# Eight tokens first at the start, later combining slots, extra products for the clock, a last output in halves

## The chip, the cores and the metric

The kernel runs on one core of one Trainium2 chip. The metric is the device time of one execution in microseconds (us); lower is better. Engines are named as in the profile: PE (TensorE, matrix products), PEld (its weight loads), DVE (VectorE), ACT (ScalarE), POOL (GpSimd), SP (SyncE, which issues most of the transfers). Each of them works through a list of instructions of its own, in order, and semaphores make one wait for another.

## What is computed

The input x has 8 sequences of 256 tokens with 256 features. Four layers follow one another, each added to its own input: an LSTM, a simple recurrent layer (RNN), a mixture of experts (MoE), and a second LSTM.

```python
x = x + lstm(x, cond, L0_Wx, L0_Wh, L0_b)      # 256 steps, one after the other
x = x + rnn(x, cond, L1_Wx, L1_Wh, L1_b)       # h = tanh(x @ Wx + b + h @ Wh)
x = x + moe(x, cond, ...)                      # below
x = x + lstm(x, cond, L3_Wx, L3_Wh, L3_b)

def step(h, c, xz_t):                          # one step of an LSTM
    ai, af, ao, ag = split(xz_t + h @ Wh, 4)
    c = sigmoid(af) * c + sigmoid(ai) * tanh(ag)
    h = sigmoid(ao) * tanh(c)

def moe(x, cond):
    w = renormalised_top_2(softmax(logits(means of spans of x, cond)))
    y = sum over 4 experts e of w[:, e] * mask[e] * (gelu(x @ ew1[e] + eb1[e]) @ ew2[e] + eb2[e])
    return y + gelu(x @ sw1 + sb1) @ sw2 + sb2          # the shared part
```

The mask switches expert 1 off for the middle third of the tokens and expert 2 off for the first third. The hidden width of an expert is 1024.

## The kernel before

Tokens are cut into 8 **blocks** of 32 steps (`BLOCK`); a block has 32 x 8 = 256 columns, with features on the partitions in two halves of 128. The place of a step in its block is its **slot**, 0 to 31.

The program is one stretch of **units**. Units 0 to 256 are the steps of the first LSTM (the RNN follows two steps behind), 257 and 258 are the middle (gating, the second LSTM's start), and from unit 259 (`SECOND`) on come the 256 steps of the second LSTM. In each step PE makes the 32 small products `z_half<-h,wh` (16 columns each, fp16), DVE sums their parts (`zs`, L1350), ACT takes the tanh of the gates (`cell<-zs`, L1051), DVE makes `prod`, `cell` and `o_scaled`, ACT `tanh_c`, and DVE `h_seq` and `h` (L1373, L1374, L1378), all twice, once for each half of the features. Then the next step's `z_half` can start. While DVE and ACT do this, PE makes other products that the step's list holds behind its `z_half`: in the first LSTM **early products** (the first LSTM's own inputs `x @ Wx` and the RNN's, block by block) up to unit 56 and then **expert products**, which go on far into the second LSTM. A planner at the top of the program places them with a room for each unit, counted in halves of 128 columns; a whole product has 256 columns, and a matrix of fp32 costs two records in the trace for each product.

Since PE works in order, whatever stands behind one step's `z_half` must be done before the next step's `z_half`. Nearly all PE products are recorded at one line, that of the helper `mm` (L656), so they are told apart by their tiles.

Names the change touches:
- `max_row`, `max_spread`, `first_h_product`, `keep_warm`, `transposes`, `x_product`: PE's work before step 1. The 16 products of block 0 (four `fill`s of four) are made in the four banks `z_half`, taken by ACT or DVE into `xz`, and `lay` (ACT, L1072) puts eight steps of `xz` into the bank in which `z_half` accumulates.
- `take_fill` (ACT, L1153 to L1159) takes early products out of their bank; `bulk`, `down` and `up` are the three banks they use in turn. The first expert products are made in `up` and `down` too.
- `first_h3` (PE, `bulk<-vec,wx`, four products of 8 columns) prepares the second LSTM's initial state in some units of the first.
- The `zeros` products (128x512, two records each) clear the four `z_half` banks in the middle.
- `combine` (DVE, L526 to L532): in the second LSTM's block n it builds the MoE output of block n + 1 one operation per step, from slot `COMBINE_SLOT` on. `COMBINE_OPS` is the number of operations: for blocks 1 to 7 they are 7, 9, 7, 7, 9, 9, 9. The last is always the shared part (`x<-x,w`, L526).
- The second LSTM's input products for block n + 1 (`bulk<-x,wx`, `z_rnn<-x,wx`) are made two at a time in slots 20 to 27 (`PRODUCTS_SLOT_3`). Ahead of the first stands a wait on `x2_op` for all of the block's combining operations.
- `take_x3` (DVE, L1798) adds the LSTM's output to its input in slots 19 and 31; `out_transposes` (PE, L995), `take_out` (ACT, L1254) and `store` (SP, L629) bring the block out.

```python
PRODUCTS_SLOT_3 = 20
COMBINE_SLOT = 10
...
if slot == PRODUCTS_SLOT_3:
    pe.wait_ge(rest_act, FILLS)
    pe.wait_ge(x2_op, combined_before(n + 2))
...
if 0 <= slot - COMBINE_SLOT < COMBINE_OPS[n + 1]:
    combine(dve, n + 1, slot - COMBINE_SLOT)
```

Of the kernel before, what the change touches and what calls it, by code (L numbers as in the profile page):

```python
# [37 lines left out]
P = 128  # L38
# [14 lines left out]
LOAD_SLOT = 7  # L53
LOAD_SHARED_SLOT = 12
COMBINE_SLOT = 10
# [16 lines left out]
def cond_residual_kernel(nc, x, cond_1024, L0_Wx, L0_Wh, L0_b, L1_Wx, L1_Wh, L1_b, gate_w, gate_b, time_w, time_b,  # L72
# [81 lines left out]
    left = [room(u) for u in range(UNITS)]  # L154
# [15 lines left out]
    xT_unit[1] = -3  # L170

    def place_early(n, fill):
# [14 lines left out]
        for r in range(2 * HALVES):  # L187
            fill_unit[n, fill] = place(2, ("fill", n, fill, r))
# [4 lines left out]

    for n in range(1, BLOCKS):
# [7 lines left out]
    def act_filled(n, fill):  # L202

        return fill // 2 + 1 if n == 0 else EARLY_FILLS * (n - 1) + fill + 4

    def dve_filled(fill):
        return fill // 2 + 1
# [35 lines left out]
    for n in range(len(RUNS)):  # L243
# [5 lines left out]
               for c in range(1, BLOCKS) for e, slot in ((0, LOAD_SLOT - 1), (E, LOAD_SHARED_SLOT)))  # L249
# [5 lines left out]
                + 1.6 * (0 <= u - L3_STEP - 15 < GATES) for u in range(UNITS)]  # L255
    lays_in = [[] for _ in range(UNITS)]
    for o in range(2 * OCTETS):
# [4 lines left out]
        for m in range(HALVES):  # L262
            window = list(range(first + LAID * (i - 1) + 1, first + LAID * i - 1))
            if o == OCTETS + 1:
# [20 lines left out]
    with ExitStack() as ctx:  # L285
# [93 lines left out]
        x3 = rnn_xz[:, 0].rearrange("p t h b -> p (t h b)").rearrange("p (h b t) -> p h b t", h=HALVES, b=B)  # L379
        out_rows = rnn_xz[:, 1].rearrange("p t h b -> p (t h b)").rearrange("p (j d) -> p j d", j=XTILES)  # L380
# [155 lines left out]
        def _(sp):  # L536
# [94 lines left out]


# [5 lines left out]
            for s in range(T):  # L638
                n, slot = divmod(s, BLOCK)
                if slot == 6 and n > 0:  # L640
                    store(n - 1)
                if slot == LOAD_SLOT and n + 1 < BLOCKS:
# [4 lines left out]
            store(BLOCKS - 1)  # L647
# [6 lines left out]
        def _(pe):  # L654
# [18 lines left out]
            def x_product(bank, fill, r, rhs, done, first=True):  # L673
# [4 lines left out]
                last = mm(tb(bank[:, j * TOK:(j + 1) * TOK]), wx[:, k, c:c + P], rhs[:, :, k, :],  # L678
# [28 lines left out]
            def first_h_product(fill):  # L707


                for j in range(2):  # L710
                    c = gate_column(2 * (fill % 2) + j, fill // 2)
                    for k in range(HALVES):
                        mm(start_banks[fill][:, j * TOK:j * TOK + B], wh[:, k, c:c + P], cond_T()[:, k],
                           j == k == 0, False)
# [63 lines left out]

            def expert_products(u):
                here = products_in[u]  # L780
                for n in here:
# [10 lines left out]
                    if kind == "up":  # L792
                        if first:
# [13 lines left out]
                    else:  # L807
                        if first:
                            pe.wait_ge(hid_ready, q + 1)
                            if g == 0 and run > 0:  # L810
# [14 lines left out]

            def keep_warm():
# [10 lines left out]
            keep_warm()  # L837
            first_h_product(1)
            keep_warm()
            first_h_product(2)  # L840
            max_row(0)
            transposes(0, up_ps)
            first_h_product(3)
            max_spread(0)
# [5 lines left out]
            for fill in range(FILLS):  # L850
                for r in range(2 * HALVES):
                    x_product(start_banks[fill], fill, r, x1[:, 0:BLOCK], fill_ps, False)
                if fill == 1:
                    pe.wait_ge(vec_ready, 2)
                    max_row(1)
                    transposes(1, up_ps)
                if fill == 2:
                    max_spread(1)
# [3 lines left out]

            pe.wait_ge(xT_ready, 2 * HALVES)
            for n in range(2):
                mm(up_ps[:, 0:TOK], ones[:], wh[:, 0, 0:TOK], True, True)
            pe.wait_ge(wh_split, 1)

            def early_products(u):
                for kind, n, fill, r in early_in[u]:
                    item = EARLY_NO[n, fill]  # L870
                    if r == 0 and item >= EARLY_BANKS:
# [4 lines left out]
                        else:  # L876
                            pe.wait_ge(act_fill, act_filled(n_b, fill_b))
                    elif r == 0 and item == 0:
                        pe.wait_ge(act_fill, act_filled(0, RNN_FILL))
                    if kind == "x":  # L880
# [7 lines left out]
                    else:  # L888
                        x_product(early_bank(n, fill), fill, r, tokens, fill_ps)
# [23 lines left out]

            for s in range(T + RNN_LAG):
# [5 lines left out]
                if r is not None:  # L920
                    if r[2] == 0:
                        mm(up_ps[:, 0:TOK], ones[:], wh[:, 0, 0:TOK], True, True)
                        pe.wait_ge(w1_split, 1)
# [930 lines left out]
```

## Time and profile before

| what | value |
|---|---|
| three runs | 1340.65, 1341.12, 1342.78 us (median 1341.12) |
| profiled execution | 1340.59 us, of which the span of the trace is 1338.8 us |
| PE busy | 1252.3 us (94%) |
| DVE busy | 1101.9 us (82%) |
| ACT busy | 743.4 us (56%) |
| mean granted clock of PE | 0.942 of full speed |

Busy shares are averages over the whole span. A record starts when its instruction starts on the engine; records of PE overlap, since a product's end lies after the start of the next one. A granted clock of 1.00 is 2.4 GHz, 0.50 is 1.2 GHz. Idle time in brackets at the end of a row is the time that the engine stood still just before it, with the instruction that ended it.

### The profile page before, as it was taken

What the parts mean: (1) busy time and instruction counts of PE and PEld (TensorE: products, weight loads), DVE (VectorE), ACT (ScalarE), POOL (GpSimd) and SP (SyncE); (2) the same over time, 40 slices, a digit from 0 to 9 for tenths busy, and PEclk for the clock granted to TensorE, in tenths of its full rate; (3) what the DMA queues carried; (4) which work ended last, traced back from release to release, by engine and by line L of the source; (5) the groups of instructions that cost most, each with busy time, mean ns of one, the idle gap of its engine ahead of it and who ended that gap; (6) DMA issues with size and microseconds to landing.
All of it is one profiled execution on the core that took longest, in us unless ns stands there. A gap on an engine that the chain in (4) does not pass through costs nothing.

```text
span 1338.8 us, 57736 instructions
## 1 busy us (share of the span) xinstructions
PE 1252.3 (94%) x23011; PEld 1097.2 (82%) x23011; DVE 1101.9 (82%) x8252; ACT 743.4 (56%) x2920; POOL 0.6 (0%) x6
## 2 busy tenths in 40 slices
PE   9999999999999999999999999999999999986433
PEld 8888888888988898988888888888888888875432
DVE  5888878888888888888878878888887888878775
ACT  4766655656665666664646455554645555553442
POOL 0000000000000000000000000000000000000000
PEclk8999989999999999998999999999999999995555
DMA  5364110010100101010020010100101010020000
GB/s 167 115 213 159 66 66 11 11 55 14 50 11 11 50 19 50 11 43 10 11 96 18 11 64 12 42 18 11 57 11 49 26 36 32 11 65 3 10 3 9
DMA packets 28603, 57.76 MB, mean 43 GB/s; under 512 B 3161, under 2 KB 12973, under 8 KB 27565
## 3 DMA queue, kind: packets, MB, share of 16 engines
q1 hardware_dynamic: 28180, 54.03, 12.1%
q8 instruction: 180, 2.95, 0.9%
q14 instruction: 91, 0.74, 0.2%
q10 hardware_dynamic: 152, 0.04, 0.0%
HBM read 34.67 MB, written 19.40 MB: 40 GB/s over the span
## 4 chain that ended last, share of the span: by engine, by line
PE 78%; DVE 15%; ACT 3%; issue 1%; DVEq 0%; ACTq 0%
PE z_half L656 29%; PE up L656 19%; PE down L656 19%; PE z_rnn L656 7%; PE bulk L656 4%; DVE prod L1356 2%; DVE cell L1362 2%; ACT cell L1051 2%; DVE zs L1350 2%; DVE h_seq L1373 2%; DVE h L1378 2%; DVE o_scaled L1367 1%; DVE h L1374 1%; ACT z_half L1072 1%; DVE rnn_zs L1406 0%
## 5 line engine op out<-in xcount | busy, mean ns | idle before, releaser
L656 PEld LDWEIGHTS z_half<-h,wh 128*128 128x128 f16 x16320 | 450.4, 97 | 175.0 <-DVE h L1378 152.2
L656 PE MATMUL z_half<-h,wh 128*128 128x16 f16 x16320 | 492.0, 170 | 75.5 <-DVE h L1378 73.4
L1051 ACT ACTIVATE cell<-zs 128x32 f32<-128x32 f32 x1020 | 215.6, 230 | 362.1 <-DVE zs L1350 361.1
L656 PE MATMUL up<-x,up_w 128*128 128x256 f32 (+1 forms) x1362 | 320.1, 360 | 0.2 <-ACT hid L1115 0.2
L656 PE MATMUL down<-hid,down_w 128*128 128x256 f32 (+1 forms) x1344 | 316.8, 361 | 0.2 <-ACT y L1105 0.2
L1350 DVE TENSOR_REDUCE zs<-z_half 128x32 f32<-128x64 f32 x1020 | 212.9, 224 | 121.1 <-PE z_half L656 115.0
L1087 ACT ACTIVATE tanh_c<-cell 128x8 f32<-128x8 f32 x1024 | 214.3, 209 | 167.6 <-DVE cell L1362 127.7
L656 PEld LDWEIGHTS up<-x,up_w 128*128 128x128 f32 x1362 | 232.3, 191 | 21.7 <-ACT hid L1115 0.4
L656 PEld LDWEIGHTS down<-hid,down_w 128*128 128x128 f32 x1344 | 228.9, 191 | 21.1 <-issue 0.2
L1356 DVE SCALAR_TENSOR_TENSOR prod<-cell 128x16 f32<-128x16 f32 x1024 | 176.1, 172 | 54.1 <-ACT cell L1051 7.0
L1378 DVE TENSOR_TENSOR h<-h_seq,h 128x8 f16<-128x8 f32 x1024 | 170.5, 167 | 26.7
L1362 DVE SCALAR_TENSOR_TENSOR cell<-prod 128x8 f32<-128x8 f32 x1024 | 170.7, 167 | 0.0
L1367 DVE TENSOR_SCALAR o_scaled<-cell 128x8 f32<-128x8 f32 x1024 | 169.0, 165 | 0.0
L1373 DVE TENSOR_TENSOR h_seq<-o_scaled,tanh_c 128x8 f32<-128x8 f32 x1024 | 167.5, 164 | 0.0
L1374 DVE TENSOR_TENSOR h<-o_scaled,tanh_c 128x8 f16<-128x8 f32 x1024 | 163.3, 159 | 0.0
L1115 ACT ACTIVATE hid<-up,vec 128x256 f32<-128x256 f32 x288 | 118.6, 462 | 1.9 <-PE up L656 1.9
L656 PE MATMUL z_rnn<-rnn_h,w 128*128 128x16 f16 x2040 | 88.3, 169 | 0.0
L1072 ACT ACTIVATE z_half<-xz,lay_scale 128x512 f32<-128x512 f32 x128 | 85.9, 674 | 1.2 <-DVE xz L1424 1.0
L1093 ACT ACTIVATE rnn_h<-rnn_zs 128x16 f32<-128x16 f32 x256 | 55.4, 216 | 34.3 <-DVE rnn_zs L1406 3.4
L656 PEld LDWEIGHTS z_rnn<-rnn_h,w 128*128 128x128 f16 x2040 | 69.4, 96 | 0.0
L656 PE MATMUL bulk<-x,wx 128*128 128x256 f32 (+1 forms) x240 | 67.1, 405 | 0.3 <-DVE x L1767 0.3
L1417 DVE SCALAR_TENSOR_TENSOR rnn_h<-rnn_h 128x16 f16<-128x16 f32 x255 | 44.8, 176 | 8.7
(191 smaller groups left out, 699.6 us busy)
## 6 DMA issues: line engine op xcount, KB each, us to landing
expert_out<-y SPq DMA_DIRECT2D x36, 256.0 KB, 2.0
wh<-expert_out SPq DMA_DIRECT2D x28, 256.0 KB, 5.9
x_products<-y SPq DMA_DIRECT2D x12, 512.0 KB, 3.2
xz<-x_products SPq DMA_DIRECT2D x6, 1024.0 KB, 5.0
up_w<-in_L_cond_ew_dram SPq DMA_DIRECT2D x4, 1024.0 KB, 8.5
down_w<-in_L_cond_ew_dram SPq DMA_DIRECT2D x4, 1024.0 KB, 9.6
x_rows<-in_x_dram SPq DMA_DIRECT2D x16, 128.0 KB
wx<-in_L_cond_Wx_dram SPq DMA_DIRECT2D x2, 1024.0 KB, 7.5
```

The source lines that it names most:

```text
L656: return nc.tensor.matmul(out_ap, lhsT, rhs, start=start, stop=stop, skip_group_check=True)
L1051: nc.scalar.activation(cell[:, m, 1:1 + GATES].rearrange("p g b -> p (g b)"), zs[:, m].rearrange("p g b -> p (g b)"), ACT.Tanh, scale=gate ...
L1072: nc.scalar.activation(z_banks[o % 2][m][:].rearrange("p (c a b) -> p c a b", a=PARTS, b=B), source[:, :, None, :].to_broadcast([P, LAID * ...
L1087: nc.scalar.activation(tanh_c[:, m], cell[:, m, 0], ACT.Tanh, scale=0.5).then_inc(cell_tanh, 1)
L1115: last = nc.scalar.activation(hid[:, q % 4, j * TOK:(j + 1) * TOK], up_ps[:, j * TOK:(j + 1) * TOK], ACT.Gelu_apprx_tanh, bias=bias)
L1350: nc.vector.reduce_sum(zs[:, m], z_of(step, m).rearrange("p g a b -> p g b a"), AX_X).then_inc(zs_ready, 1)
L1356: nc.vector.scalar_tensor_tensor(prod[:, m], cell[:, m, 2:4], 1.0, cell[:, m, 0:2], ALU.add, ALU.mult).then_inc(prod_ready, 1)
L1362: nc.vector.scalar_tensor_tensor(cell[:, m, 0], prod[:, m, 0], 0.5, prod[:, m, 1], ALU.mult, ALU.add).then_inc(cell_ready, 1)
L1367: nc.vector.tensor_scalar(o_scaled[:, m], cell[:, m, GATES], 1.0, H_SCALE / 2, ALU.add, ALU.mult)
L1373: nc.vector.tensor_tensor(h_seq[:, slot, m], o_scaled[:, m], tanh_c[:, m], ALU.mult).then_inc(h_parts, 1)
L1374: nc.vector.tensor_tensor(h16[:, step % LAID, m, 0], o_scaled[:, m], tanh_c[:, m], ALU.mult).then_inc(h_parts, 1)
L1378: nc.vector.tensor_tensor(h16[:, step % LAID, m, 1], h_seq[:, slot, m], h16[:, step % LAID, m, 0], ALU.subtract).then_inc(h_ready, 1)
```

## The change

The change moves work in five parts of the program.

1. **Start.** Block 0's input products are made for its first eight tokens only (64 columns) before step 1, and for the other 24 (192 columns) in units 1 to 4, in the three early banks. The `zeros` products are made in the four `z_half` banks ahead of them, and the `keep_warm` products are doubled at two places. The search for the largest RNN weight and the split of the RNN's weights move later on DVE and ACT (into steps 0 and 1). The early products end at unit 60 in place of 56, and everything that the planner places behind them moves.
2. **Hand-over and trail.** `fill_gap` makes products that nothing reads: up to three in units 60 to 63, and three in each unit behind the last expert product (from unit 466, step 207 of the second LSTM, to the end). The first expert products wait until ACT has taken the last early products out of `up` and `down`.
3. **`first_h3` and middle.** The units with `first_h3` get one half-product more. The `zeros` products of the middle move behind the `logits` products.
4. **Slots.** `COMBINE_SLOT` goes from 10 to 12, `LOAD_SLOT` from 7 to 8, `LOAD_SHARED_SLOT` from 12 to 15; `PRODUCTS_SLOT_3` stays at 20.
5. **End.** The last block's output goes out in two halves of 16 steps, one transfer each, the first half at slot 20 of the last block.

```diff
-LOAD_SLOT = 7
-LOAD_SHARED_SLOT = 12
-COMBINE_SLOT = 10
+LOAD_SLOT = 8
+LOAD_SHARED_SLOT = 15
+COMBINE_SLOT = 12
...
-            return 2 * (u % LAID == RNN_LAG) + (u % LAID == RNN_LAG + 4) + 2 * (first_h3_at(u) is not None)
+            return 2 * (u % LAID == RNN_LAG) + (u % LAID == RNN_LAG + 4) + (first_h3_at(u) is not None)
...
-    left = [room(u) for u in range(UNITS)]
+    left = [room(u) + {1: 1.5, 2: 0.5}.get(u, 0) for u in range(UNITS)]
...
+            def write_zeros(fill):
...
+                mm(start_banks[fill][:].rearrange("p (n c) -> p n c", c=P), zeros[:],
+                   zeros[:, None, :].to_broadcast([P, 4, P]), True, True)
...
+            def fill_gap(u):
+                if u == EARLY_END - 1:
+                    pe.wait_ge(expert_dma[0], 32)
+                    pe.wait_ge(act_fill, act_filled(*LAST_BULK))
+                if EARLY_END - 1 <= u <= EARLY_END + 2:
+                    for i in range((ROOM_FIRST - len(products_in[u]) - 2 * len(early_in[u])) // 2):
+                        mm(bulk0[:, 0:TOK], ones[:], up_w[:, 0, 0, 0:TOK], True, True)
+                if LAST_UNIT < u < UNITS - 1:
+                    for i in range(3):
+                        mm(up_ps[:, 0:TOK], ones[:], up_w[:, 0, 0, 0:TOK], True, True)
...
                             if q >= 1:
                                 pe.wait_ge(hid_ready, q)
+                            else:
+                                pe.wait_ge(act_fill, act_taken(*LAST_UP))
...
+            def last_transpose(half, k, bank):
+
+                pe.wait_ge(x3_ready, 2 * BLOCKS - 1 + half * (k + 1))
+                nc.tensor.transpose(bank[:, half * D + k * P:half * D + (k + 1) * P],
+                                    x3_last[:, half, k].rearrange("p b t -> p (b t)"), ident[:]).then_inc(out_ps, 1)
...
+            def store_last(half):
+                t = (BLOCKS - 1) * BLOCK + half * HALF_BLOCK
+                sp.wait_ge(out_ready, BLOCKS + 2 * half)
+                sp.dma_start(out[:, t:t + HALF_BLOCK, :], out_rows[:, half, :]).then_inc(stored, 16)
```

The first place is DVE in slots 19 and 20 of the second LSTM's block 1, where the MoE output of block 2 is built with nine operations. Names: `x<-x,rnn_h` is the last weighted expert, `rnn_xz<-h_seq,x` is `take_x3`, `x<-x,w` the shared part; `h` and `zs` belong to the LSTM's step. Before, the end of slot 17 and what follows:

```order
L1378 TENSOR_TENSOR h<-h_seq,h 128x8 [waits h_parts]
L532 TENSOR_TENSOR x<-x,rnn_h 128x512 [waits x2_op]
L1350 TENSOR_REDUCE zs<-z_half_0 128x32 [waits z_ready] x2
...
L1378 TENSOR_TENSOR h<-h_seq,h 128x8 [waits h_parts]
L526 TENSOR_TENSOR x<-x,w 128x512 [waits x2_op,y_loaded4]
L1350 TENSOR_REDUCE zs<-z_half_0 128x32 [waits z_ready] x2
...
L1798 SCALAR_TENSOR_TENSOR rnn_xz<-h_seq,x 128x8x16 [waits h_parts,out_ps]
L1798 SCALAR_TENSOR_TENSOR rnn_xz<-h_seq,x 128x8x16
L1350 TENSOR_REDUCE zs<-z_half_0 128x32 [waits z_ready] x2
```

Of the change, the end of slot 19 and what follows (between `zs` and `h` stand the step's other operations in both):

```order
L1476 TENSOR_TENSOR h<-h_seq,h 128x8 [waits h_parts]
L543 TENSOR_TENSOR x<-x,rnn_h 128x512 [waits x2_op]
L1898 SCALAR_TENSOR_TENSOR rnn_xz<-h_seq,x 128x8x16 [waits h_parts,out_ps]
L1898 SCALAR_TENSOR_TENSOR rnn_xz<-h_seq,x 128x8x16
L1448 TENSOR_REDUCE zs<-z_half_0 128x32 [waits z_ready] x2
...
L1472 TENSOR_TENSOR h<-o_scaled,tanh_c 128x8
L1476 TENSOR_TENSOR h<-h_seq,h 128x8 [waits h_parts]
L537 TENSOR_TENSOR x<-x,w 128x512 [waits x2_op,y_loaded4]
L1448 TENSOR_REDUCE zs<-z_half_0 128x32 [waits z_ready] x2
```

The two last combining operations moved from slots 17 and 18 to slots 19 and 20: the first now stands ahead of `take_x3` in one step, the second behind the `h` of slot 20.

The second place is PE in slot 20 of the second LSTM's block 6 (unit 471), where the expert products have ended. Before:

```order
L656 MATMUL z_half_0<-h,wh 128x16 [waits h_ready]
L656 MATMUL z_half_0<-h,wh 128x16 x15
L656 MATMUL bulk<-x,wx 128x256 [waits out_ready,x2_op,rest_act]
L656 MATMUL bulk<-x,wx 128x256
L656 MATMUL z_half_0<-h,wh 128x16 [waits h_ready]
```

Of the change:

```order
L674 MATMUL up<-up_w,ones 128x256 x3
L674 MATMUL z_half_0<-h,wh 128x16 [waits h_ready]
L674 MATMUL z_half_0<-h,wh 128x16 x15
L674 MATMUL z_half_0<-h,wh 128x16 [waits h_ready]
L674 MATMUL z_half_0<-h,wh 128x16 x15
L674 MATMUL bulk<-x,wx 128x256 [waits out_ready,x2_op,rest_act]
L674 MATMUL bulk<-x,wx 128x256
L674 MATMUL up<-up_w,ones 128x256 x3
L674 MATMUL z_half_0<-h,wh 128x16 [waits h_ready]
```

The wait on `x2_op` stands where it stood, between one step's `z_half` and the next one's, and three products of `fill_gap` follow each step's work. In blocks 1, 4 and 5 the same wait is followed by expert products.

The third place is PE at the hand-over, units 60 and 61 of the change (`up<-x,w` is the last early product, `up<-x,up_w` the first expert product, `z_rnn` the RNN's):

```order
L674 MATMUL up<-x,w 128x256
L674 MATMUL bulk<-up_w,ones 128x256 [waits act_fill,expert_dma0]
L674 MATMUL bulk<-up_w,ones 128x256
L674 MATMUL z_half_1<-h,wh 128x16 [waits h_ready]
...
L674 MATMUL z_rnn<-rnn_h,w_16 128x16 [waits rnn_h_ready]
L674 MATMUL z_rnn<-rnn_h,w_16 128x16 x7
L674 MATMUL up<-x,up_w 128x256 [waits act_fill,expert_dma0,x1_ready]
L674 MATMUL up<-x,up_w 128x256 x2
L674 MATMUL z_half_1<-h,wh 128x16 [waits h_ready]
```

Before, the row `up<-x,up_w` waits for `expert_dma0` and `x1_ready` alone, and no unit has the products `bulk<-up_w,ones`; the wait for `act_fill`, ACT's taking of the last early product, is new.

## Rows read from the trace of the kernel before

**Rows 1.** The page: the chain that ended last, share of the span by engine.

```profile
PE 78%; DVE 15%; ACT 3%; issue 1%; DVEq 0%; ACTq 0%
```

**Rows 2.** Windows: length, busy time of each engine (instructions), then PEclk, DMA, GB/s.

```profile
10.00:20.00 10.00, 10.00 (x38) 8.84 (x37) 3.80 (x13) 4.42 (x8) 0.00 (x0) 0.51 0.29 78
...
170.00:180.00 10.00, 8.26 (x189) 7.16 (x190) 8.49 (x71) 6.33 (x26) 0.00 (x0) 0.87 0.15 57
...
610.00:620.00 10.00, 9.57 (x157) 8.24 (x156) 7.89 (x62) 4.45 (x20) 0.00 (x0) 0.72 0.01 2
...
1200.00:1210.00 10.00, 3.99 (x131) 3.66 (x128) 9.37 (x61) 3.41 (x16) 0.00 (x0) 0.57 0.18 55
```

**Rows 3.** Timeline, slot 20 of block 1, PE: start, length, engine, line, tiles, count.

```profile
822.61 0.96 PE L656 MATMUL z_half<-h,wh 128*128 128x16 f16 x32
823.42 1.11 PE L656 MATMUL bulk<-x,wx 128*128 128x256 f32 x4
825.08 0.96 PE L656 MATMUL z_half<-h,wh 128*128 128x16 f16 x32
```

**Rows 4.** Timeline, slots 18 to 20 of block 1, DVE.

```profile
820.34 0.69 DVE L526 TENSOR_TENSOR x<-x,w 128x512 f32<-128x512 f32 x1
...
822.83 0.67 DVE L1798 SCALAR_TENSOR_TENSOR rnn_xz<-h_seq,x 128x128 f32<-128x128 f32 x2
...
823.41 0.42 DVE L1350 TENSOR_REDUCE zs<-z_half 128x32 f32<-128x64 f32 x2
...
825.21 0.17 DVE L1378 TENSOR_TENSOR h<-h_seq,h 128x8 f16<-128x8 f32 x1
```

**Rows 5.** Timeline, PE and ACT around the first expert products.

```profile
170.16 0.96 PE L656 MATMUL z_half<-h,wh 128*128 128x16 f16 x32 [0.57 <-DVE h L1378]
...
172.62 0.82 ACT L1153 ACTIVATE y<-down,vec 128x256 f32<-128x256 f32 x2
...
177.57 1.02 PE L656 MATMUL z_half<-h,wh 128*128 128x16 f16 x32 [1.31 <-DVE h L1378]
...
181.58 1.05 PE L656 MATMUL z_half<-h,wh 128*128 128x16 f16 x32
...
184.85 0.95 PE L656 MATMUL z_half<-h,wh 128*128 128x16 f16 x32
```

**Rows 6.** Timeline, PE, first and last step around `first_h3`, and three products.

```profile
600.62 0.96 PE L656 MATMUL z_half<-h,wh 128*128 128x16 f16 x32
...
626.14 1.54 PE L656 MATMUL down<-hid,down_w 128*128 128x256 f32 x6
627.60 0.96 PE L656 MATMUL z_half<-h,wh 128*128 128x16 f16 x32
```

**Rows 7.** Timeline, the start: PE, ACT, DVE; the last row is from the middle.

```profile
15.04 6.38 PE L656 MATMUL z_half<-x,wx 128*128 128x256 f32 x16
...
27.38 0.35 ACT L1044 ACTIVATE cell<-xz 128x32 f32<-128x32 f32 x2
...
30.21 0.35 DVE L1350 TENSOR_REDUCE zs<-z_half 128x32 f32<-128x64 f32 x2
...
689.84 3.76 PE L656 MATMUL z_half<-x,wx 128*128 128x64 f32 x32 [0.16 <-DVE x L1767]
```

**Rows 8.** Timeline, PE in the middle.

```profile
683.50 0.59 PE L656 MATMUL z_half<-zeros 128*128 128x512 f16 x2
```

**Rows 9.** Timeline, PE, two steps of the second LSTM behind its last expert product.

```profile
1201.58 1.02 PE L656 MATMUL z_half<-h,wh 128*128 128x16 f16 x32 [1.52 <-DVE h L1378]
...
1328.37 1.02 PE L656 MATMUL z_half<-h,wh 128*128 128x16 f16 x32 [1.50 <-DVE h L1378]
```

**Rows 10.** Timeline, the end: DVE, ACT, SP.

```profile
1331.10 0.65 DVE L1798 SCALAR_TENSOR_TENSOR rnn_xz<-h_seq,x 128x128 f32<-128x128 f32 x2
...
1332.96 0.59 ACT L1254 COPY rnn_xz<-bulk 128x512 f32<-128x512 f32 x1 [2.32 <-PE bulk L995]
1333.57 1.11 SPq L629 DMA_DIRECT2D out_dram<-rnn_xz  x2
```

More of the change, by code:

```diff
@@ L187, in place_early @@
         for r in range(2 * HALVES):
-            fill_unit[n, fill] = place(2, ("fill", n, fill, r))
+            fill_unit[n, fill] = place(1.5 if n == 0 else 2, ("fill", n, fill, r))
         at = fill_unit[n, fill] + 1
@@ L192, in place_early @@
         free_from.append(at + 1)
+    for fill in range(FILLS):
+        place_early(0, fill)
     for n in range(1, BLOCKS):
@@ L641, in _ @@
                     store(n - 1)
+                if slot == HALF_BLOCK + 6 and n == BLOCKS - 1:
+                    store_last(0)
                 if slot == LOAD_SLOT and n + 1 < BLOCKS:
@@ L671, in transposes, with x_product @@
                 last.then_inc(xT_ps, 1)
-            def x_product(bank, fill, r, rhs, done, first=True):
+            def x_product(bank, fill, r, rhs, done, first=True, a=0, b_=BLOCK):
                 j, k = r // HALVES, r % HALVES
@@ L1197, in _, with split_rnn_high @@
             lstm_cell(0)
-            lay(0, 1)
+            for m in range(HALVES):
+                lay(0, m)
             for j in range(2):
                 take_fill(0, RNN_FILL, j)
-            load_scale(rnn_scale, 1)
+            def split_rnn_high(which):
+                act.wait_ge(scales_ready, 2)
+                nc.scalar.activation(w1_16[:, 0, which], w1[:, which], ACT.Identity, scale=up_scale[:, 1:2]
+                                     ).then_inc(first_high, 1)
             for s in range(T + RNN_LAG):
@@ L1206, in _ @@
                     lstm_cell(s)
+                if s == 1:
+                    split_rnn_high(0)
+                    split_rnn_high(1)
+                if s == 2:
+                    load_scale(rnn_scale, 1)
+                    for k in range(HALVES):
+                        take_xT(1, k, up_ps)
                 if s == T - 1:
@@ L1211, in _ @@
                     rnn_step(*r)
+                for fill in act_fills[s]:
+                    take_fill(*fill)
                 if s < T:
@@ L1254, in take_out, with take_last @@
                 nc.scalar.copy(out_rows[:].rearrange("p j d -> p (j d)"), bulk0[:]).then_inc(out_ready, 1)
+            def take_last(half):
+                act.wait_ge(out_ps, BLOCKS + 1 + half)
+                if half == 0:
+                    act.wait_ge(stored, 16 * XTILES * (BLOCKS - 1))
+                width = D if half == 0 else P
+                nc.scalar.copy(out_rows[:, half, 0:width], bulk0[:, half * D:half * D + width]).then_inc(out_ready, 1)
             act.wait_ge(mid_act, FILLS - 1)
@@ L1801, in take_x3, with take_x3_last @@
                 last.then_inc(x3_ready, 1)
+            def take_x3_last(half):
+                a, b_ = half * HALF_BLOCK, (half + 1) * HALF_BLOCK
+                if half == 0:
+                    dve.wait_ge(out_ps, BLOCKS - 1)
+                    dve.wait_ge(x2_op, combined_before(BLOCKS))
+                dve.wait_ge(h_parts, PARTS * HALVES * (2 * T - BLOCK + b_))
+                for m in range(HALVES):
+                    last = nc.vector.scalar_tensor_tensor(
+                        x3_last[:, half, m], h_seq[:, a:b_, m, :].rearrange("p t b -> p b t"), 1 / H_SCALE,
+                        x2[:, (BLOCKS - 1) % 2, a:b_, m, :].rearrange("p t b -> p b t"), ALU.mult, ALU.add)
+                    if half == 1 or m == HALVES - 1:
+                        last.then_inc(x3_ready, 1)
             for s in range(T):
```

180 lines of the change are left out of this document (107 added, 73 removed).

## Prediction

> **What bounds the kernel now.** I read the chain of waits first: PE holds 78% of it and DVE 15% [rows 1]. That is no proof that PE is too slow, because the chain runs through each step's `z_half` into DVE, ACT and back. So I took the steps from the timeline. In slots 19 and 20 of block 1 `z_half` starts at 822.61 and again at 825.08, 2.47 us later [rows 3], and between them PE is never idle: its products of one step (1.66 us from 823.42) just fit behind the recurrence. 2.47 us is the floor; the second LSTM's steps run at it wherever PE's list is not longer. DVE has room too, but little: in slot 19 `take_x3` (0.67 us from 822.83) ends where `zs` starts at 823.41 [rows 4], so one operation of that size behind `h` is just hidden and a second is not.
>
> Then the windows, for PE's clock. Its mean over the span is 0.942; it is low (0.51, 0.87, 0.72, 0.57) in the windows at 10, 170, 610 and 1200 us [rows 2]. What the low clock costs differs: at 177 it follows an idle 1.31 us and two steps take 4.01 and 3.27 us (z at 177.57, 181.58, 184.85) [rows 5], 2.3 us over the floor. From 1201.58 to 1328.37 fifty steps take 126.79 us [rows 9], only 3.3 over 50 x 2.47, because PE has almost nothing to do there.
>
> **Slots 19 and 20 (the largest term).** Four of the seven blocks (2, 5, 6 and 7) have nine combining operations. From slot 10 they end in slot 18; from slot 12 they end in slot 20, and PE's input products of slot 20 wait for all of them. Up to now the shared operation is done at 821.03 (820.34 + 0.69) and PE's product starts at 823.42, 2.4 us later, without a wait. Two steps later the operation stands behind the last `h` of slot 20, which starts at 825.21 [rows 4]. `take_x3` started 0.6 us before the `zs` and about 0.1 us behind such an `h`, so I put it at 825.3 and its end at 826.0. PE has nothing else in its list: it stands still from 823.42 to 826.0, and the 1.66 us of slot 20 still have to run before the next `z_half`, which is ready to start at 825.08. So it starts at 827.66: 2.6 us a block. Queued behind the wait are that block's `z_half` and so the whole recurrence. In slot 19 the eighth operation (0.68 us, of the kind of 820.34) now stands ahead of `take_x3`; with the hidden room used up by one, 0.65 us are lost. 4 x (2.6 + 0.65) = **+13.0**. Bounds: 4 x 2.4 if DVE hides the pair in slot 19 and starts a little earlier, 4 x 3.5 if the semaphores add to it: +9.6 to +14.
>
> The Trainium skill, TensorE: Matmul & The Clock Gate, section "Step-by-step: what each phase is for", says that only weight loads are pulled ahead and that "The MATMULs themselves stay in program order". By that rule the ready `z_half` cannot pass the waiting product; no row here shows a ready product behind a waiting one, and without the rule the 2.6 us would vanish.
>
> **Clock after those waits.** In these 2.6 us PE has done 0.8 us of `z_half`. The nearest row is the fall at 177, behind an idle 1.31 us and a short step; its price was 2.3 us. Two products a step and expert products follow here, as there. I take one and a half falls of four: **+3.5**. Bounds 0 and 4 x 2.3 = 9.
>
> **Start.** The 16 products of 256 columns (6.38 us for the first eight at the low clock, about half that for the other eight at the full one) become 16 of 64 columns; that form takes 3.76 us in the middle [rows 7]. So 6.4 + 3.2 - 3.8 = 5.8 us leave PE's work ahead of the first gates, which come at about 21.6 in place of 27.38; the split of `Wh`, moved ahead of the RNN's weight search, is done by then. The RNN's first products still stand ahead of step 1's `z_half` and take some 0.7 of it back: `zs` of step 1 at 25.1 in place of 30.21, a gain of 5.1. Given back: DVE's RNN split in step 1 (about 1.0), ACT's RNN rows and the second block's copies in step 2 (about 0.7), `lay` in step 6 (0.2). Net -3.2 with the clock up. PE waits about 1.5 us for the second weight search in the middle of this, with little work on either side; a fall would cost 4 to 6 of the gain. Even odds: **-1.5**, bounds -5 and +2.5.
>
> **Hand-over.** The two slow steps at 177 come from an idle PE, and the products of `fill_gap` fill it: -2.3. But the first expert product now waits for ACT to take the last early one out of `up`. ACT did such a taking in the step that began at 170.16 from 172.62 to 173.44 [rows 5], behind gates, cell and the RNN's tanh: 3.28 us into the step. Then three products (626.14 to 627.60 [rows 6], 1.46 us) follow: the next `z_half` comes at 4.74 in place of 2.47, +2.3. The idle PE is 2.3 us long, and I count half a fall: **+1.2**, bounds -2.3 and +2.6.
>
> **`first_h3` steps.** From 600.62 to 627.60 nine steps take 26.98 us [rows 6], 4.75 over the floor, part of it at the low clock. One half-product more for each keeps PE busy; each step then takes about 2.7 us of PE's time at full clock (0.82 for `z_half`, 0.3 for the RNN, 0.45 for `first_h3`, 1.2 for five halves). Eight such steps are 2.2 over the floor: **-2.5**, bounds -3.5 and +1.
>
> **Middle.** Two of the four `zeros` (0.59 us for two records [rows 8]) leave the RNN's last step: **-0.5**, bounds -0.7 and 0.
>
> **Trail.** Three products that nothing reads cost nothing in a plain step (1.46 us fits into 1.66), and with the clock up the 3.3 us over the floor vanish. But in slots 20 to 27 of block 6 they come on top of two input products: five products. Between three (1.46) and three and a half (1.66) lie 0.4 us for one; five are 2.27, with 0.82 of `z_half` 3.1 us a step, 0.6 over the floor, eight times: 4.9. Units 465 and 466 have almost no product yet, so I expect the clock to be low as `fill_gap` begins: 1.5. 4.9 + 1.5 - 3.3 = **+3**, bounds -1 and +6.
>
> **End.** After the last `h` came `take_x3` (0.65 us from 1331.10), four transposes, one copy of 0.59 and two issues in 1.11 [rows 10]. With half the work ahead of the last step, one `take_x3` and a transpose lie in front of a copy of half the width, ACT and DVE each take a part, and one issue is left: 0.55 from the issue, 1.2 from the rest: **-1.8**, bounds -2.5 and -1.
>
> **Sum.** 13.0 + 3.5 - 1.5 + 1.2 - 2.5 - 0.5 + 3 - 1.8 = +14.4. The profiled execution was 1340.59, 0.5 below the median of the runs; on it the sum gives 1355.0, and I predict 1355 us.
>
> **Rivals.**
> *The clock falls after every wait in slot 20.* For it: the waits are longer than the idle time at 177. Four falls in place of one and a half: +5.7, 1361 us.
> *The clock stays up everywhere.* No fall after the waits (-3.5), at the start (-1.7) or at the hand-over (-1.2), and the trail at 0 (-3): 1345.6 us, still slower, since the waits remain. Against it: PE's idle time grows where PE waits for DVE and ACT.
> *The wait in slot 20 does not bind (not slower).* If DVE finished the shared operation before PE is through `z_half` at 823.4, the 13.0 and the 3.5 would be gone: 1338.5 us. It decides once slots 19 and 20 cost less than 1.2 us a block (the other terms give -2.1, and +2.7 is a change that can be told). Against it: the order puts the operation behind slot 20's `h`.
> *`z_half` passes the waiting product.* Then only 0.65 a block is left: 1355 - 10.4 - 3.5 = 1341 us. The order of PE's list speaks against it: the product stands ahead of `z_half`.
>
> **How the numbers follow.** Forecast (1349 to 1360 us) 0.63; falls after every wait 0.15; clock up everywhere 0.12; the two with no wait 0.10. The measurement tells about 0.2% (2.7 us) from no change. Only the last two end below 1343.8: faster 0.06, same 0.05, slower 0.89. The range reaches from below the case with the clock up to just above the case with four falls: 1344 to 1362.
>
> **What would show it.** In the trace of the change: in block 1, near 825, PE idle for some 2.6 us in front of `bulk<-x,wx`, released by DVE's shared operation, and a step of 5 us; the same in blocks 4, 5 and 6, and none in blocks 0, 2 and 3. At the hand-over one step of 4.7 us, PE released by ACT. Steps near 3.1 us in slots 20 to 27 of block 6. `zs` of step 1 near 25 us, or near 30 if the clock fell. I am wrong if PE's idle time in slot 20 is under 1 us, or if the steps between these places no longer run at 2.47 us.

## The result, and the profile after

The changed kernel takes 1355.45 us (median of four runs, 1352.34 to 1357.04); the kernel before takes 1340.88 beside it. The ratio is 1.0135, with an interval of 1.0106 to 1.0164: slower, by about 14.6 us. The forecast was 1355, a sum of +14.4.

The profiled execution is the longest of the four, 1357.04 us with a span of 1355.2. I cut both traces at the start of the same `zs` and took the floor of 2.47 us for each step from both, so that the difference can be put to places ("over the floor" is the time of the steps above 2.47 us each):

| stretch | before, us | after, us | difference | forecast |
|---|---|---|---|---|
| `zs` of step 1 | 30.21 | 27.01 | -3.20 | |
| steps 1 to 33, over the floor | 1.39 | 3.55 | +2.16 | start in all -1.5 |
| steps 57 to 65 (hand-over) | 2.47 | 3.97 | +1.50 | +1.2 |
| steps 225 to 255 (`first_h3` and after) | 8.43 | 5.24 | -3.19 | -2.5 |
| middle, last `zs` to first `zs` | 17.87 | 19.15 | +1.28 | -0.5 |
| blocks 1, 4, 5 and slots 19, 20 of block 6 | 0.79 | 20.81 | +20.02 | +16.5 |
| rest of steps 193 to 255 (trail) | 3.21 | 5.75 | +2.54 | +3 |
| end, last `zs` to end of span | 9.59 | 6.34 | -3.25 | -1.8 |

The stretches left out (steps 33 to 57, 65 to 225, blocks 0, 2 and 3) give -1.5, and the whole is +16.4, as the two executions differ.

The largest line is the wait in slot 20. The timeline of PE in slot 20 of block 1 of the changed kernel, which answers to [rows 3]:

```profile
820.01 0.96 PE L674 MATMUL z_half<-h,wh 128*128 128x16 f16 x32
824.06 1.92 PE L674 MATMUL bulk<-x,wx 128*128 128x256 f32 x4 [3.09 <-issue]
825.77 1.49 PE L674 MATMUL up<-x,up_w 128*128 128x256 f32 x4
827.05 1.02 PE L674 MATMUL z_half<-h,wh 128*128 128x16 f16 x32
```

and DVE in slots 19 and 20, which answers to [rows 4]:

```profile
820.23 0.68 DVE L543 TENSOR_TENSOR x<-x,rnn_h 128x512 f32<-128x512 f32 x1
820.83 0.65 DVE L1898 SCALAR_TENSOR_TENSOR rnn_xz<-h_seq,x 128x128 f32<-128x128 f32 x2
821.39 0.35 DVE L1448 TENSOR_REDUCE zs<-z_half 128x32 f32<-128x64 f32 x2
...
823.19 0.17 DVE L1476 TENSOR_TENSOR h<-h_seq,h 128x8 f16<-128x8 f32 x1
823.27 0.69 DVE L537 TENSOR_TENSOR x<-x,w 128x512 f32<-128x512 f32 x1
```

The shared operation ends at 823.27 + 0.69 = 823.96 and PE's product starts at 824.06. The profile writes "issue" where the releaser should stand, but DVE's end 0.1 us before points to it, and e3 below names it. The order of DVE's list makes the operation late, not its load: it starts right behind slot 20's last `h`, and the load that it also waits for was issued at 806.04 and landed 3.3 us later. That `h` is done at 823.36, so the next `z_half` has all its inputs from there on; it starts at 827.05, behind the waiting products. The two pieces of slot 19 are there too: the eighth operation and `take_x3` end at 821.48, while `z_half` had been started at 820.01 and `zs` would be due 0.8 us later. The waits of PE for "issue" over the whole span of the changed kernel (total, times, longest):

```profile
PE bulk L674 <- issue: 12.4, 4, 3.1
```

Four waits of 3.1 us: blocks 1, 4, 5 and 6. Blocks 0, 2 and 3 have none. What stands behind each wait ran slower than at the full clock: 1.28 us from 825.77 to 827.05 for expert products of 256 and 128 columns, and 0.71 for the same two forms one step later (828.87 to 829.58). The windows of the changed kernel that answer to [rows 2], with the one around 825 (busy time by engine, then PEclk, DMA, GB/s):

```profile
10.00:20.00 10.00, 8.75 (x64) 8.13 (x64) 5.31 (x16) 4.69 (x12) 0.00 (x0) 0.93 0.60 185
20.00:30.00 10.00, 9.85 (x99) 8.87 (x98) 5.56 (x38) 4.87 (x14) 0.00 (x0) 0.73 0.75 246
...
180.00:190.00 10.00, 7.73 (x110) 6.36 (x106) 5.43 (x46) 3.74 (x17) 0.00 (x0) 0.83 0.08 28
...
610.00:620.00 10.00, 9.94 (x185) 9.06 (x184) 9.02 (x72) 5.36 (x23) 0.00 (x0) 1.00 0.01 2
...
820.00:830.00 10.00, 6.91 (x98) 5.86 (x98) 5.49 (x35) 1.97 (x9) 0.00 (x0) 0.83 0.01 2
...
1200.00:1210.00 10.00, 10.00 (x162) 8.74 (x161) 7.34 (x58) 5.40 (x22) 0.00 (x0) 1.00 0.29 101
```

The clock is at 1.00 at 610 and at 1200, where it was low before, and low at 825, behind the wait. The mean over the span rose from 0.942 to 0.984, and the kernel is slower all the same: before, most of the low clock lay in the last 137 us (1201.5 on), where PE has little work.

The hand-over, PE and ACT of the changed kernel, which answers to [rows 5]:

```profile
179.74 0.34 PE L674 MATMUL z_rnn<-rnn_h,w 128*128 128x16 f16 x8
182.36 2.78 PE L674 MATMUL up<-x,up_w 128*128 128x256 f32 x6 [2.27 <-ACT y L1228]
184.93 1.05 PE L674 MATMUL z_half<-h,wh 128*128 128x16 f16 x32
...
181.39 0.82 ACT L1228 ACTIVATE y<-up,vec 128x256 f32<-128x256 f32 x2
```

PE stands still for 2.27 us until ACT has taken the last early product, as forecast; then the clock falls at 182.5, and the three products take 2.57 us in place of 1.46. In slot 21 of block 6 of the changed kernel five products lie in one step, which answers to no row of before:

```profile
1240.99 1.11 PE L674 MATMUL bulk<-x,wx 128*128 128x256 f32 x4
1241.93 1.46 PE L674 MATMUL up<-up_w,ones 128*128 128x256 f32 x6
1243.23 0.95 PE L674 MATMUL z_half<-h,wh 128*128 128x16 f16 x32
...
1246.28 0.95 PE L674 MATMUL z_half<-h,wh 128*128 128x16 f16 x32
```

These steps take 3.05 us, 0.58 over the floor. The end of the changed kernel, which answers to [rows 10]:

```profile
1350.72 0.65 DVE L1911 SCALAR_TENSOR_TENSOR rnn_xz<-h_seq,x 128x128 f32<-128x128 f32 x2
1351.14 0.33 PE L1062 MATMUL bulk<-ident,rnn_xz 128*128 128x128 f32 x1 [2.15 <-DVE rnn_xz L1911]
...
1351.51 0.27 ACT L1343 COPY rnn_xz<-bulk 128x128 f32<-128x128 f32 x1 [1.25 <-PE bulk L1062]
1351.80 0.29 DVE L1944 COPY rnn_xz<-z_rnn 128x128 f32<-128x128 f32 x1 [0.42 <-PE z_rnn L1062]
1352.11 0.61 SPq L646 DMA_DIRECT2D out_dram<-rnn_xz  x1
```

From `take_x3` to the first issue it is 1.39 us in place of 2.47, and from there to the end of the span 3.1 in place of 5.2.

### The profile page after: what moved, and what is told of

It reads as the page before. It is cut to its first block, busy times and chain, and to the rows that moved or that the text cites. A ratio compares the mean times of both kernels' runs of the same rounds, so it can differ in the third digit from the quotient of the medians.

```text
span 1355.2 us, 58418 instructions
## 1 busy us (share of the span) xinstructions
PE 1317.8 (97%) x23345; PEld 1149.0 (85%) x23345; DVE 1098.5 (81%) x8252; ACT 743.8 (55%) x2931; POOL 0.5 (0%) x6
## 4 chain that ended last, share of the span: by engine, by line
PE 84%; DVE 11%; ACT 2%; issue 2%; DMA 0%; SPq 0%; POOL 0%; ACTq 0%; DVEq 0%; POOLq 0%
PE z_half L674 30%; PE up L674 22%; PE down L674 20%; PE z_rnn L674 7%; PE bulk L674 5%; DVE prod L1454 2%; DVE cell L1460 2%; ACT cell L1121 2%; DVE zs L1448 1%; DVE h_seq L1471 1%; DVE h L1476 1%; DVE o_scaled L1465 1%; DVE h L1472 1%; DMA x_rows<-in_x_dram 0%; DVE rnn_zs L1504 0%
## 5 line engine op out<-in xcount | busy, mean ns | idle before, releaser
L674 PEld LDWEIGHTS down<-hid,down_w 128*128 128x128 f32 x1362 | 231.9, 191 | 21.5
L674 PE MATMUL up<-up_w,ones 128*128 128x256 f32 x288 | 76.5, 403 | 0.0
L674 PEld LDWEIGHTS up<-up_w,ones 128*128 128x128 f32 x288 | 53.6, 197 | 6.2
```

Of the source, the lines that this page charges most:

```text
L674: return nc.tensor.matmul(out_ap, lhsT, rhs, start=start, stop=stop, skip_group_check=True)
```

## The experiments

Kernels that were timed together shared a chip and the runs of the kernel before; its medians were 1336.25 (the first four), 1336.36 (the next four) and 1335.03 (the last three). The changed kernel itself was not timed beside them. Its 1355.45 is 14.6 us above the 1340.88 that it was timed beside and 19 above these medians, and e4 and e6 below, whose times stay at or above that of the changed kernel, are 19.7 and 21.8 us above theirs. So totals of different sets can be compared to some 5 us only; where less is at stake, the steps in the traces decide. "Over the floor" is worked out as in the table above, from the starts of `zs` in the profiled execution.

**e1_before_slots: the slot numbers alone, in the kernel before.**

```diff
-LOAD_SLOT = 7
-LOAD_SHARED_SLOT = 12
-COMBINE_SLOT = 10
+LOAD_SLOT = 8
+LOAD_SHARED_SLOT = 15
+COMBINE_SLOT = 12
```

> The kernel before with the three slot numbers of the change alone (load 8, shared load 15, combining 12). Theory (the wait of slot 20): four of seven blocks lose 3.2 to 5.5 us in slots 19 and 20, so 1354 to 1362 us; the trace shows PE idle for about 3 us ahead of the first product of slot 20 in blocks 1, 4, 5 and 6, and nothing there in blocks 0, 2 and 3. Rival (the change's loss sits in the start, the hand-over and the trail): at most 1345 us.

Measured: 1352.49 us, ratio 1.012 (1.0081 to 1.0159), 16 us more; the time lies 1.5 us below the range of the theory and far above that of the rival. PE's waits in its trace (total, times, longest):

```profile
PE bulk L656 <- issue: 12.3, 4, 3.1
```

The steps of slot 19 are 3.05 us, those of slot 20 are 6.66, 5.34, 6.57 and 5.38. Three numbers alone bring a loss of the size of the whole change's; the rival falls.

**e2_after_combine11: the changed kernel with combining one slot earlier.**

```diff
-LOAD_SHARED_SLOT = 15
-COMBINE_SLOT = 12
+LOAD_SHARED_SLOT = 14
+COMBINE_SLOT = 11
```

> The changed kernel with combining from slot 11 and the shared load at 14. Theory: the last operation of nine falls in slot 19, before PE's product of slot 20, so the four waits go (3.6 to 5.5 us each by the trace of the change, 17 in all) and only some 0.6 us a block in slot 19 stay: 1336 to 1341 us. Rival (the loss sits elsewhere): within 3 us of the changed kernel, 1352 to 1358 us.

Measured: 1341.11 us (10 runs), ratio 1.0035 (1.002 to 1.0049). The waits are gone but for one of 0.4 us in block 1, and blocks 1, 4 and 5 are 1.1, 0.7 and 0.8 over the floor in place of 4.4 to 5.7. The time lies at the upper edge of what the theory gave, and the kernel is still slower than before by 5 us. Half of that is slot 19 (2.5 us in blocks 1, 4, 5 and slots 19 and 20 of block 6, against before); the rest of the change loses the other half on balance (0.2 to 4 us by the interval).

**e3_after_filled_wait: the wait kept, with PE busy in it.**

```diff
+                        if COMBINE_OPS[n + 1] == 9:
+                            for i in range(5):
+                                mm(bulk[0][:, 0:TOK], ones[:], up_w[:, 0, 0, 0:TOK], True, True)
                         pe.wait_ge(x2_op, combined_before(n + 2))
```

> The changed kernel with five products that nothing reads ahead of the wait on the combining operations in slot 20 of blocks 1, 4, 5 and 6; the wait itself stays. Theory (the wait costs 2.6 us, what lies above that is the clock that falls in it): steps of 5.1 us in slot 20 in place of 6.1 to 7.9, the granted clock stays at 1.00 there, 1346 to 1351 us. Rival (the excess over 2.6 us is a late release by DVE): slot 20 stays at 6 us and more and the time at 1352 to 1358 us.

Measured: 1352.54 us, 1.5 us above the theory's range and inside the rival's; the steps decide, and they are the theory's. Slot 20 takes 5.03, 5.04, 5.04 and 5.67 us in place of 6.52, 6.10, 6.66 and 7.92 in the changed kernel. PE in slot 20 of block 1 of this kernel:

```profile
821.70 0.96 PE L674 MATMUL z_half<-h,wh 128*128 128x16 f16 x32
822.51 2.41 PE L674 MATMUL bulk<-up_w,ones 128*128 128x256 f32 x10
825.72 1.13 PE L674 MATMUL bulk<-x,wx 128*128 128x256 f32 x4 [0.80 <-DVE x L537]
...
827.34 0.95 PE L674 MATMUL z_half<-h,wh 128*128 128x16 f16 x32
```

With a shorter wait the profile names the releaser: DVE, L537. It comes no earlier: `bulk<-x,wx` starts 4.02 us behind its step's `z_half`, and 4.05 in the changed kernel. Behind it the clock stays up, as this window of e3 shows (PEclk 1.00, where the changed kernel has 0.83):

```profile
820.00:830.00 10.00, 9.20 (x113) 7.62 (x110) 6.96 (x47) 3.04 (x13) 0.00 (x0) 1.00 0.01 2
```

The wait itself is worth 2.57 us a block (5.04 - 2.47) and slot 19 0.59, in all four blocks 12.9 over those of before, where 13.0 was forecast. (0.63 of the 12.9 is block 6's 5.67: three products of `fill_gap` behind two input products, which the forecast had counted in the trail.) The rest of the 20.0 in the changed kernel, 7 us, is the clock. Two effects are told apart here: PE cannot go on, and what it does afterwards runs at 1.2 GHz.

**e4_after_take_first: ACT takes the last early product at the beginning of unit 61.**

```diff
+                if s == EARLY_END:
+                    for fill in act_fills[s]:
+                        take_fill(*fill)
                 if 0 < s < T:
                     lstm_gates(s)
```

> The changed kernel with ACT taking the last early product at the beginning of unit 61, ahead of the gates, in place of behind the RNN's tanh. Theory (the first expert product waits for that taking): the step of 6.1 us becomes 2.5 to 2.8, the clock stays up, 3 to 4 us less than the changed kernel, about 1352 us. Rival (the product waits for its weights or for x1): the step stays at 6 us and the time does not change.

Measured: 1355.95 us, no gain that the total shows, against the expectation. In the trace the step is 2.82 us in place of 6.07, and steps 57 to 65 are 0.71 over the floor in place of 3.97. PE in unit 61 of this kernel:

```profile
181.26 0.35 PE L674 MATMUL z_rnn<-rnn_h,w 128*128 128x16 f16 x8
181.90 1.53 PE L674 MATMUL up<-x,up_w 128*128 128x256 f32 x6 [0.30 <-ACT y L1228]
183.27 0.95 PE L674 MATMUL z_half<-h,wh 128*128 128x16 f16 x32
```

So the reason for the wait is shown, and its size. That profile, the longest of the four executions (1359.61 us), is 5.9 us longer than the changed kernel's in the other stretches: 1.3 in steps 225 to 255 (a fall at 611.6), 2.4 in blocks 1, 4 and 5 (behind the waits, where the clock falls in both), 1.4 up to step 33, and small parts. A gain of 3 us in one place can be hidden by where the clock happens to fall in the others.

**e5_after_start_filled: two products in the idle time of the start.**

```diff
                 if fill == 1:
+                    for i in range(2):
+                        keep_warm()
                     pe.wait_ge(vec_ready, 2)
```

> The changed kernel with two more products that nothing reads ahead of the second weight search at the start, where PE stood idle for 1.06 us at 17.4. Theory (this idle time makes the clock fall at 18.7, and the RNN's first products then take 4.4 us in place of 2.2): the clock stays at 1.00 up to 30 us, zs of step 1 comes at 24.5 to 25.5 us in place of 27.0, and the time falls by about 2 us. Rival (the clock falls because of the small products of 8 and 64 columns around it): low again before 25 us, zs of step 1 at 27 to 28 us.

Measured: 1353.02 us; `zs` of step 1 at 23.99, the clock at 1.00 up to 677 us. The RNN's first products and `z_half` of step 1 in this kernel:

```profile
17.32 0.27 PE L737 MATMUL down<-ident,w_max 128*1 128x128 f32 x1
...
20.57 1.13 PE L674 MATMUL bulk<-x,w 128*128 128x256 f32 x4
...
23.21 0.94 PE L674 MATMUL z_half<-h,wh 128*128 128x16 f16 x32
```

From the RNN's first product to `z_half` it is 2.64 us; in the changed kernel it is 4.43 (21.80 to 26.23). The same two products in the combined kernel below did not keep the clock up (it fell at 14.4, `zs` at 25.99), so what they buy is a better chance: the clock falls before step 1 in all six profiles of the changed start without them (`zs` at 27.01 to 28.56) and in one of the four with them (e5, e8, e9, e10: 23.99 to 25.99).

**e6_after_zeros_back: the middle's clearing where it was.**

```diff
                 if s >= T:
+                    zero_bank(2 * (s - T))
+                    zero_bank(2 * (s - T) + 1)
...
-                if s == T + RNN_LAG - 1:
-                    zero_bank(0)
-                    zero_bank(1)
...
-            zero_bank(2)
-            zero_bank(3)
```

> The changed kernel with the clearing of the z_half banks in the middle put back among the last RNN steps, as before. Theory (moving it left small products alone there, and the clock fell at 680.8): no low clock between 676 and 690, and the middle, from the last zs of the first LSTM to the first of the second, takes 17.9 us as before, in place of 19.0 to 19.2. Rival (the clock falls there by chance of its timing, as one of four profiles of the moved order did not show it): 19 us again.

Measured: 1358.12 us; the middle takes 19.30 us, and the clock falls at 682.1. The theory fails: the clock falls without the move too. The mean granted clock of this kernel in the window:

```profile
680.00:685.00 5.00, 5.00 (x41) 3.41 (x38) 2.85 (x21) 0.42 (x2) 0.00 (x0) 0.71 0.18 66
```

**e7_after_fewer_fillers: one product of `fill_gap` beside input products, and two steps earlier.**

```diff
-                if LAST_UNIT < u < UNITS - 1:
-                    for i in range(3):
+                if LAST_UNIT - 2 < u < UNITS - 1:
+                    n, slot = divmod(u - SECOND, BLOCK)
+                    products = n < BLOCKS - 1 and x_products_3_at(slot) is not None
+                    for i in range(1 if products else 3):
```

> The changed kernel with one product of fill_gap in place of three in slots 20 to 27 of block 6, and fill_gap from step 205 on in place of 207. Theory (five products are 0.58 us over the floor, and the clock falls because steps 205 and 206 have nothing): steps 213 to 219 at 2.47 in place of 3.05, steps 207 and 208 at 2.47 in place of 3.60 and 2.86, 5 to 6 us less than the changed kernel over steps 205 to 225, about 1350 us. Rival (without three products the clock falls there): steps of 2.75 as in the kernel before, low clock near 1240, 2 to 3 us less.

Measured: 1351.9 us, where about 1350 was expected. Steps 205 to 211 are 0.09 over the floor in place of 1.61, steps 213 to 225 0.02 in place of 4.03: 5.5 us, as the theory said. No step there takes 2.75.

**e8_combined: the edits of e2 and of e4 to e7 together**, with combining from slot 11 and `take_x3` of the first half moved from slot 19 to slot 20 in blocks 0 to 6.

```diff
-                if slot == HALF_BLOCK + 3:
-                    if n < BLOCKS - 1:
-                        take_x3(n, 0, HALF_BLOCK)
+                if slot == HALF_BLOCK + 4 and n < BLOCKS - 1:
+                    take_x3(n, 0, HALF_BLOCK)
```

> The changed kernel with all of these: combining from slot 11, take_x3 of the first half in slot 20, the taking of the last early product first in unit 61, the two start products, the zeros put back, and fill_gap with one product in slots with input products and from step 205 on. Theory (the change's parts are worth what the trace shows, and the losses are the waits): the waits of slot 20 gone (17 us), slot 19 at the floor (2.3), hand-over 3.3, trail 5 to 6, start up to 2, middle 1: 1326 to 1331 us, faster than before by 0.5% or more. Rival (removing one wait brings the clock down or a wait up elsewhere): 1334 us and more.

Measured: 1328.39 us (6 runs, 1326.72 to 1328.6), ratio 0.9934 (0.9918 to 0.995), as the theory said: 8 us below the kernel before and far below the changed one. Blocks 1, 4 and 5 are 0.62, 0.24 and 0.25 over the floor, the trail 0.37 in all, the hand-over 0.70. PE in slot 20 of block 1:

```profile
816.25 0.96 PE L674 MATMUL z_half<-h,wh 128*128 128x16 f16 x32
817.60 1.10 PE L674 MATMUL bulk<-x,wx 128*128 128x256 f32 x4 [0.40 <-issue]
...
819.19 0.95 PE L674 MATMUL z_half<-h,wh 128*128 128x16 f16 x32
```

**e9_combined_more_zeros: the combined kernel with two of the middle's clearings made twice.**

```diff
                 if s >= T:
                     zero_bank(2 * (s - T))
+                    zero_bank(2 * (s - T))
```

> The combined kernel with the two clearings among the last RNN steps made twice each (two more products of 512 columns, 0.6 us each). Theory (the middle's 19.1 us come from a clock that falls among small products): the clock stays at 1.00 from 670 to 685, the middle takes 17.4 to 18.2 us, and the time is about 1 us below the combined kernel. Rival (the fall has another cause, or the added products cost as much as they save): 18.5 us or more, no change of the time.

Measured: 1325.82 us, ratio 0.9926 (0.9897 to 0.9954), and the middle takes 19.43 us with the clock low from 675.1. The rival holds: whatever brings the clock down in the middle, two more products did not stop it in this execution. Its median was not timed beside that of e8 and is no proof of a gain.

**e10_combined_no_gap_fill: the combined kernel without `fill_gap`.**

```diff
-                if LAST_UNIT - 2 < u < UNITS - 1:
+                if False:
```

> The combined kernel without the products of fill_gap in the trail and in units 60 to 63. Theory (they keep the clock up where PE has nothing to do): the clock is at 0.50 for most of the last 125 us, the steps from 221 on take 2.52 us in place of 2.47 and those with input products 2.75, the end after the last zs 0.5 to 1 us more; units 57 to 65 lose 0 to 2.5 us; 3 to 6 us more in all, 1331 to 1335 us. Rival (the recurrence, not PE, bounds these steps, and the low clock costs nothing): within 1.5 us of the combined kernel.

This edit reached less than the expectation says: the products in units 60 to 63 stayed, only those of the trail went. Measured: 1328.18 us (11 runs), 2.4 above e9, which it was timed beside but which also has the doubled clearings; its own ratio to before is 0.9941 (0.9923 to 0.9959), and that of e8, from which it differs by this edit alone, 0.9934. So the totals don't show the gain, and the rival's "within 1.5 us" is not excluded by them; the steps decide. Two of its windows, PEclk at 0.50:

```profile
1230.00:1240.00 10.00, 4.02 (x132) 3.66 (x129) 8.20 (x59) 4.02 (x17) 0.00 (x0) 0.50 0.01 2
1240.00:1250.00 10.00, 4.88 (x133) 4.24 (x130) 7.67 (x58) 5.05 (x19) 0.00 (x0) 0.50 0.04 11
```

Steps 205 to 255 are 3.17 over the floor in place of 0.32 (e8) and 0.08 (e9) with the products, so these are worth 2.9 to 3.1 us there; the end is the same in all three (6.49 to 6.51). The low clock thus costs something, against the rival, and at the lower edge of what was expected, since the end gives nothing. That the total hides it has a reason in the trace: the middle takes 17.87 us in this profile, without a fall, and 19.07 in that of e8.

**e11_before_h3_rooms: the kernel before with one half-product more in the `first_h3` units.**

```diff
-            return 2 * (u % LAID == RNN_LAG) + (u % LAID == RNN_LAG + 4) + 2 * (first_h3_at(u) is not None)
+            return 2 * (u % LAID == RNN_LAG) + (u % LAID == RNN_LAG + 4) + (first_h3_at(u) is not None)
```

> The kernel before with the one edit of the first_h3 units: five half-products in place of four. Theory (what the change gains there is the price of a clock that fell in the profile of before, at 614; where it does not fall, as in the profile with the slot numbers alone, there is nothing to gain): steps 225 to 255 take 5 us over the floor, and the time stays within 1.5 us of the kernel before. Rival (the four halves make the clock fall in most executions, and five keep it up): 2 to 3 us less than before.

Measured: 1335.26 us (12 runs), ratio 1.0003 (0.9988 to 1.0019): no difference; a gain of 2 us or more lies outside the interval. Steps 225 to 255 are 5.62 over the floor here, and 4.92 in e1, where the old four halves stand; the clock did not fall there in either. Its windows at 610 of e1:

```profile
610.00:620.00 10.00, 10.00 (x212) 8.80 (x208) 9.06 (x74) 6.22 (x25) 0.00 (x0) 1.00 0.08 28
```

The edit has no gain of its own. What the table shows as -3.19 is a fall of the clock that the first profile of before had and the two others of its order (e1, e11) have not.

## Why the prediction was right

**Slots 19 and 20** carried it. The forecast was 2.6 us of waiting in slot 20 and 0.65 in slot 19, four times; e3 measures 2.57 and 0.59, and e1 shows that the three numbers suffice. The sentence that decided was that the wait stands in PE's list ahead of the next `z_half`, so that a 0.69 us operation on DVE, two steps late, holds up the whole recurrence. The two rivals without a loss of this size are out by the rows above: PE waits 3.09 us, and `z_half`, ready at 823.36, starts at 827.05 behind the waiting products.

**The clock after the waits** was right in kind and too small: 3.5 us forecast with one and a half falls of four. All four waits were followed by a fall, and the price was 7 us, 1.1 to 2.3 in slot 20 alone (6.10 to 6.66 against 5.03 to 5.04, and 7.92 against 5.67), within the bound of 9. The count of falls is the step that failed here: it was the rival of four falls, given 0.15, that came true. Its time, 1361, did not, because a fall cost 1.8 us in place of 2.3 and the end and other terms gave more back.

**The start** gave -1.04 with steps 1 to 33 (-1.5 forecast). The clock fell, as was thought an even chance, and what was given back is 2.2 (1.9 forecast), but not all for the reasons listed: step 20 has 0.9 us for which the profile names no cause (below). The sum itself was loose: even odds of a fall at 4 to 6 us on -3.2 make about -0.7, not -1.5. And the -1.04 depends on the one profile of before: that has `zs` of step 1 at 30.21, the two others of its order (e1, e11) at 28.33 and 28.26. Against those the changed start loses 0.9 to 3.4 us in the six profiles without the two products of e5; what looked like a gain is not shown to be one.

**The hand-over** went as described: 2.27 us of waiting (2.3), then a fall; +1.5 against +1.2. Two of the six profiles with this wait (e3, e5) show no fall behind it, and there the step is 4.79 and 4.80 us, the 4.74 of the forecast.

**`first_h3`** is the step that failed in its reason while its number looked right. I took 4.75 us over the floor in [rows 6] for a cost of the program and let five halves save 2.5. e1 and e11 show that without a fall four halves cost no more than five (4.92 and 5.62): a price of one execution was booked as a gain of the edit.

**The middle** was wrong in sign: +1.28 for -0.5. The clock fell at 680.8, in the one part of the program where I had not asked for it. All later profiles of the changed program and its variants (e2 to e10) but two (e2, e10) show it, with the clearing in either place; the three profiles of before's order that I have do not (17.87 to 18.01). Without a fall the moved clearing is worth what was forecast: the middle takes 17.46 in e2. The program alone does not decide it, since e8 and e10 have the same instructions up to there and take 19.07 and 17.87. Why the clock falls there is open.

**The trail** was right in its parts: 3.05 us for a step with five products (3.1), falls ahead of `fill_gap` (1.6 for 1.5; the two units are 464 and 465, one earlier than the forecast says), +2.54 against +3.

**The end** was under-sized: -3.25 for -1.8. The issue comes 1.1 us earlier against the last `take_x3` (1.2 forecast), but I counted only one issue of 0.55 for the rest; the span ends 2.1 us earlier behind the first issue (3.1 in place of 5.2), with one transfer of 128 KB behind it in place of two.

The errors partly cancel: +3.5 from the clock after the waits and +1.8 in the middle, -1.4 at the end and -1.5 in the stretches that I had put at nothing. The total came out closer than its terms, and that is luck: the wait, the hand-over and the trail were right within 0.7 us each, the other terms were off by 0.5 to 3.5 us with either sign. The total also rests on the runs of before that stood beside it; against that kernel's later medians the change costs some 19 us, not 14.6.

## What to carry to other kernels

When a number moves a chain of operations by two steps, look for who waits for its last link, and where that wait stands in an in-order list: here a 0.69 us operation cost 2.6 us each time and 1.8 more on average at the low clock behind it. Price a low clock apart from the work: what one profile shows over the floor may be that execution's luck, and an edit that seems to remove it may have done nothing. Products that nothing reads pay where an engine is idle and its step is at a floor set by others (2.9 to 3.1 us in 50 steps), and cost 0.58 us a step where that step is already full.

## What I had not expected of the hardware

The kernel before varies from one set of runs to the next by more than the first three suggested: medians of 1335.0 to 1340.9, single runs from 1329.5 to 1343. Its profile and that of e1 differ in where the clock is low: 30.21 and 28.33 us to the first `zs`, 8.43 and 4.92 over the floor in steps 225 to 255, with the same instructions there.

In step 20 of the first LSTM of the changed kernel and its variants, PE stops for 0.5 to 1.4 us between two products of one group, without a wait of the program:

```profile
76.37 0.17 PE L674 MATMUL z_rnn<-rnn_h,w 128*128 128x16 f16 x1
77.47 0.33 PE L674 MATMUL z_rnn<-rnn_h,w 128*128 128x16 f16 x7 [0.93 <-issue]
```

In the kernel before, e1 and e11 there is no such stop. No experiment was made on it, and its cause stays open.
